# One-hot matrices of a group built by two comparisons of 512 columns instead of one of 1024

### What does this kernel compute?

```python
edge_index = jnp.stack([src, dst])
h = jnp.maximum(_layernorm(x, axis=-1), 0.0)
x = x + _L0_gnn_ref(h, L0_gnn_weight, src, dst, edge_type_16)   # relation weights, segment_sum
h = jnp.maximum(_layernorm(x, axis=-1), 0.0)
x = x + _L1_gnn_ref(h, edge_index, L1_gnn_W_l, L1_gnn_b_l, L1_gnn_W_r)   # mean of the neighbours
h = jnp.maximum(_layernorm(x, axis=-1), 0.0)
x = x + _L2_gnn_ref(h, edge_index, edge_attr_32, ...)   # edge MLP, segment_sum, node MLP
h = jnp.maximum(_layernorm(x, axis=-1), 0.0)
x = x + _L3_gnn_ref(h, edge_index, edge_type_8, ...)   # attention over incoming edges
```

### What was edited?

The comparison of 128x1024 in `onehots` becomes two of 128x512, one after the other, each over four slots. The semaphore is raised by the second alone. The fourth layer is untouched.

```diff
             def onehots(g, b):
 
-                V.tensor_tensor(oh[:, b], iota_n[:].unsqueeze(1).broadcast_to([P, SG, P]), drel[:, g * SG:(g + 1) * SG].unsqueeze(2).broadcast_to([P, SG, P]),
-                                ALU.is_equal).then_inc(s("oh"), 1)
+                for j in range(0, SG, SG // 2):
+                    last = V.tensor_tensor(oh[:, b, j:j + SG // 2], iota_n[:].unsqueeze(1).broadcast_to([P, SG // 2, P]),
+                                           drel[:, g * SG + j:g * SG + j + SG // 2].unsqueeze(2).broadcast_to([P, SG // 2, P]), ALU.is_equal)
+                last.then_inc(s("oh"), 1)
```

### Where does the old version spend its time?

How to read it: one execution, slowest core, us unless ns; L and a number is a source line. 1 busy time by engine, 2 the same in 40 slices (tenths; PEclk the granted TensorE clock), 3 DMA queues, 4 the chain that set the end, 5 groups by cost and what they waited for, 6 DMA issues and landing times.

```text
span 2173.0 us, 27985 instructions
## 1 busy us (share of the span) xinstructions
PE 1499.0 (69%) x8443; PEld 1336.2 (61%) x8443; DVE 1063.7 (49%) x2433; ACT 486.9 (22%) x1153; POOL 1472.2 (68%) x1509
## 2 busy tenths in 40 slices
PE   6584333343579998856889898888867566657683
PEld 3254333333579998856788887787725446656583
DVE  6774111111478977725333323333366774555677
ACT  4100000000079988701110000010232211111110
POOL 5777777777377777770777777777147777777740
PEclk9765555555579988956655555556667876656686
DMA  8533131312112221111333333333064332323220
GB/s 279 191 81 102 26 103 27 84 40 60 26 34 46 46 45 41 41 27 31 70 67 65 63 69 63 63 67 66 13 228 138 86 87 76 80 73 82 67 63 15
DMA packets 159863, 159.27 MB, mean 73 GB/s; under 512 B 108361, under 2 KB 111993, under 8 KB 158748
## 3 DMA queue, kind: packets, MB, share of 16 engines
q1 hardware_dynamic: 111372, 89.07, 14.4%
q0 software_dynamic: 48352, 68.42, 14.3%
HBM read 118.71 MB, written 46.06 MB: 76 GB/s over the span
## 4 chain that ended last, share of the span: by engine, by line
POOL 58%; issue 19%; PE 11%; DVE 6%; DMA 3%; SPq 1%; ACT 1%; POOLq 0%; DVEq 0%; ACTq 0%
POOL flat L583 58%; PE ps L1369 4%; PE ps L1391 2%; DMA table<-flat 2%; PE ps L1344 1%; DVE flat L825 1%; PE ps L1644 1%; PE ps L1319 1%; PE ps L1356 1%; PE ps L1328 1%; DVE oh L785 1%; DMA flat<-table,flat 0%; DVE var L665 0%; PE ps L1514 0%; PE ps L1588 0%
## 5 line engine op out<-in xcount | busy, mean ns | idle before, releaser
L583 POOL DMA_INDIRECT flat<-table,flat x1061 | 1048.7, 988 | 405.6 <-issue 321.4
L1391 PE MATMUL ps<-flat,oh 128*128 x1664 | 310.4, 364 | 314.3 <-DMA flat<-table,flat 286.5
L1391 PEld LDWEIGHTS ps<-flat,oh 128*128 128x128 f32 x1664 | 294.4, 275 | 340.9 <-issue 338.7
L785 DVE TENSOR_TENSOR oh<-iota_n,drel 128x1024 f32<-128x1024 f32 x156 | 190.8, 1224 | 562.9 <-PE ps L1391 372.0
L583 POOL DMA_INDIRECT flat<-table,tile_idx x359 | 349.5, 973 | 112.4 <-issue 109.1
L1356 PE MATMUL ps<-msg,oh 128*128 128x64 f32 x832 | 187.4, 419 | 65.0 <-ACT msg L1212 65.0
L1356 PEld LDWEIGHTS ps<-msg,oh 128*128 128x128 f32 x832 | 178.2, 325 | 73.5 <-issue 73.5
L1369 PE MATMUL ps<-uvT,flat 128*128 128x192 bf16 x2200 | 209.3, 261 | 15.7 <-ACT flat L1194 15.1
L1369 PEld LDWEIGHTS ps<-uvT,flat 128*128 128x128 bf16 x2200 | 202.1, 106 | 21.6 <-issue 15.8
L1514 PEld LDWEIGHTS ps<-uvT,ohT 128*128 128x128 f32 x832 | 192.5, 317 | 17.8
L825 DVE TENSOR_SCALAR flat<-flat,iota_node 128x512 bf16<-128x512 f32 x330 | 190.8, 578 | 10.9
(11 more groups left out here) (320 smaller groups left out, 1421.2 us busy)
## 6 DMA issues: line engine op xcount, KB each, us to landing
table<-flat SPq DMA_DIRECT2D x52, 512.0 KB, 4.8
drow<-slot_node SPq DMA_DIRECT2D x104, 256.0 KB, 3.5
flat<-table,flat POOLq DMA_INDIRECT x1061, 2.5
flat<-edge_attr_by_slot SPq DMA_DIRECT2D x52, 128.0 KB, 3.8
edge_attr_padded<-edge_attr SPq DMA_DIRECT2D x1, 6250.0 KB
flat<-table,tile_idx POOLq DMA_INDIRECT x359, 2.6
flat<-tile_source SPq DMA_DIRECT2D x22, 256.0 KB, 3.3
edge_attr_by_slot<-flat SPq DMA_DIRECT2D x2, 2048.0 KB, 6.9
```

The source lines that it names most:

```text
L583: nc.gpsimd.indirect_dma_start(dest(t % PLACES), None, table, at_).then_inc(tile_gat[k % TRING], 16)
L785: V.tensor_tensor(oh[:, b], iota_n[:].unsqueeze(1).broadcast_to([P, SG, P]), drel[:, g * SG:(g + 1) * SG].unsqueeze(2).broadcast_to([P, SG ...
L1391: last = T.matmul(acc[:, bass.ds(n[j] * pitch + shift, width)], oh[:, b % 2, j, :], got[:, bass.ds(place[j], width)], start=False, stop=Tr ...
```

### How long did it take before?

| | |
|---|---|
| time, median of 3 runs | 2181.24 us (2177.1 to 2183.3) |
| the profiled execution | 2174.79 us, span 2173.0 us |
| mean granted TensorE clock | 0.663 |
| TensorE busy | 1499.0 us (69%) |
| VectorE busy | 1063.7 us (49%) |
| ScalarE busy | 486.9 us (22%) |
| GpSimd busy | 1472.2 us (68%) |
| chain of waits | GpSimd 58%, issue 19%, TensorE 11%, VectorE 6%, DMA 3% |

### What did the forecast say?

The prediction took GpSimd issuing gathers, 58% of the chain of waits, to pace most of the kernel. Its terms summed to 1 - 6 - 3 + 4 = -4 us, giving 2177 us, range 2168 to 2188.

### Faster or slower?

Faster: a run takes 0.53% less time than it did.

| | before | halves |
|---|---|---|
| time, median of 16 runs each, taken in turns | 2176.83 us | 2167.03 us |
| ratio, 95% interval | | 0.9947 [0.9929, 0.9965] |
| the profiled execution, span | 2173.0 us | 2161.8 us |
| VectorE busy | 1063.7 us | 1075.4 us |
| GpSimd busy | 1472.2 us | 1462.5 us |

The change makes the kernel 0.53% faster: by the ratio 11.5 us of 2177, with an interval of 7.6 to 15.5 us. The two medians alone differ by 9.8 us. VectorE became 11.7 us busier and GpSimd 9.7 us less busy, though it issues the same 1509 instructions.

What follows compares the result with a forecast made beforehand.

Steps and rivals of the forecast that it cites:

- The mechanism: Gathers started during a one-hot wait for its end; a shorter instruction lets go earlier, if GpSimd gets in between halves.
- strongest way to slower: VectorE holds on between adjacent halves: nothing gained, up to 0.1 us added at most of 156 one-hots; about 2190 us.
- the +4 for gathers that meet the end of a one-hot: All three layers: the second half holds such gathers up to 0.1 us later, over some 50 meetings; plus 4 us.
- the -3 of the mean layer: Mean layer: the same stall is met at some six one-hots, and halves shorten it; minus 3 us.
- Opening of the first layer (its first 12 groups), -6: First layer's opening: some 12 one-hots cost the full 0.9 us, with halves about 0.4; minus 6 us.
- VectorE in the chain of the mean layer's picks: Mean layer's first 130 us: about ten one-hots stand in the chain, each pair 0.1 us longer; plus 1 us.

Runs made afterwards that it cites:

- quarters: Each whole 1024-column one-hot comparison of the kernel before became four of 256 columns everywhere; 2162.89 us, ratio 0.9935 [0.9911, 0.9958].

### Why the direction was right and the size wrong

**The measured outcome and its main cause.** Cutting each 1024-column comparison, which makes the one-hot of a group, in two made the kernel 0.53% faster (ratio 0.9947 [0.9929, 0.9965]; medians 2176.83 and 2167.03 us), because GpSimd's gathers, which pace most of the first two layers, wait less for VectorE. A gather that starts while a one-hot is already running stops and goes on only when that VectorE instruction ends. What it takes beyond its usual 0.945 us is called its stall. Before, 100 gathers lost 35.9 us so; with halves 126 lost 25.9 us, the longest stall 0.47 us in place of 1.01. The first layer ended 4.25 us earlier and the mean layer got 4.5 us shorter, at the same mean granted TensorE clock in the first (0.58) and nearly the same in the second (0.80 and 0.81). Halves in the first layer's first 12 groups alone gave 0.9971 [0.9957, 0.9985], halves in the mean layer alone 0.997 [0.9951, 0.9989], each where its halves were.

**The mechanism was forecast, and the traces bear it out but for one condition.** The prediction read from two rows that a gather needs something about 0.13 us after its start that a one-hot holds until its end. In the trace before, 83 gathers were stalled by over 0.05 us on a one-hot, and all of them went on within 0.02 us of its end. With halves 115 were, of which 98 went on at the end of a second half and 16 at the end of a first, again to within 0.02 us. The condition that the prediction lacked is which of the two came first. In the trace before, every gather so stalled had started at least 0.09 us after the one-hot. Where the one-hot started between 0.04 us before the gather and 0.13 us after it, the gather took its usual 0.94 us in all 28 cases, though the one-hot was running 0.13 us into it:

```profile
408.81 0.95 POOL L583 DMA_INDIRECT flat<-table,flat  x1 [0.30 <-issue]
408.92 1.23 DVE L785 TENSOR_TENSOR oh<-iota_n,drel 128x1024 f32<-128x1024 f32 x1 [6.23 <-PE ps L1391]
```

The longest stall seen in all kernels was 1.05 us with pieces of 1024 columns, 0.47 with 512 and 0.29 with 256. The Trainium skill describes such a lock ("SBUF — State Buffer", section "SBUF: two separate sides"): VectorE and GpSimd share a pair of ports to SBUF, an exclusive lock that an instruction keeps to its end; VectorE takes it in a two-port mode, or with two SBUF inputs against a GpSimd instruction that reads SBUF. The traces agree as far as the one-hots go: comparisons of two SBUF operands stalled 100 of the 134 gathers that had one running 0.13 us after their start, while additions with one operand in PSUM (line 963 before) stalled none of 48. That the thing held is this port was not tested by itself. The traces differ from the page in one thing: it has the lock go to whichever starts first for its whole instruction. Here 98 one-hots of the kernel before started 0.13 to 0.8 us into a gather of 0.94 us and took 1.21 to 1.23 us as ever. Only the five that started from 0.04 us before a gather to 0.01 us after it took longer, 1.25 to 1.30 us; which suggests that a gather holds what both need only for a moment near its start.

**The rival fell.** The prediction's strongest way to slower was that VectorE doesn't let go between adjacent pieces. It does: a gather that started 0.15 us after the one-hot took 1.89 us before and 1.34 us with halves. No run took the wait away altogether, with a comparison of a form that stalls no gather.

**The sum was 1 - 6 - 3 + 4 = -4 us, and the median landed 1 us below the range of 2168 to 2188.** The prediction gave 0.60 to a change within 0.3% and only 0.27 to what came, a kernel faster by more. Two terms of the sum failed, the +4 for gathers that meet the end of a one-hot and the -3 of the mean layer. Term by term, by the two traces:

- Opening of the first layer (its first 12 groups), -6: its stalls fell by 5.3 us (10.1 to 4.8), the whole first layer's by 4.6, and its end came 4.25 us earlier. The term was a little too high: ten one-hots, and not twelve, held a gather for over 0.75 us. With the stalls halved, VectorE itself, with 7.25 us per group, stands in the chain where GpSimd did. The chain of the kernel with halves:

```profile
140.11 1.28 DVE oh L786 x2
141.39 2.40 DVE ohT L803 x4
143.79 0.02 issue
143.81 3.62 DVE flat L809
```

- Mean layer, -3: its length fell by 4.5 us (5.05 with the halves there alone). The prediction took six stalls from 0.9 to 0.4 us each. In the trace seven of over 0.6 us, 5.6 us together, were gone, and the gathers that came in their place brought no more: all other stalls of the layer summed to 11.6 us before, and all its stalls to 11.5 with halves.
- Gathers that meet the end of a one-hot, +4: this is the term that failed most. It was put at 50 meetings with up to 0.1 us each. The rest of the first layer and the third layer together went from 8.7 to 9.7 us of stalls, 1 us more, and the third layer's length stayed (574.17 and 574.25 us). The short stalls, under 0.2 us, did grow there, from 46 with 2.9 us to 72 with 5.9 us. But the same stretches also held eight stalls of 0.4 to 1.0 us, which the prediction didn't count: stalls of over 0.2 us fell from 5.8 to 3.8 us and gave two of these three back.
- VectorE in the chain of the mean layer's picks (its start, where tiles taken by matrix products in place of gathers set the pace), +1: the pair is 0.06 us longer and not 0.1, which on some ten groups makes 0.6 us.

With the measured sizes (-5.3, +1 and -4.5, the last with the longer pair in it) the sum is about -8.8 us; the traces have -8.7 us at the fourth layer's start, inside the interval of 7.6 to 15.5 us. What of the timed difference lies beyond 8.7 us (1.1 us by the medians, 2.8 by the ratio) is not explained; the fourth layer's own length varies by over 6 us between profiles of the same code. The level moved too: the kernel before had a median of 2181.24 us over 3 runs and 2176.83 over 16. Of the 10.0 us by which the forecast of 2177 was too high, 4.4 are this shift, and 5.6 the change's own size.

**What the whole cost, and why it didn't show.** VectorE became 11.7 us busier for a gain of about that size. It idled 562.9 us before the one-hots, so the longer pair is paid only where the picks pace the mean layer. In that stretch shorter stalls are worth little. Gathers took over the chain of the mean layer at 739.22 us before and only at 810.39 us with halves. That fits the 108 gathers, and not 104, that had been issued between 600 and 740 us: gathers that are further ahead leave the pace to the picks for longer.

### What carries over to other kernels?

Where GpSimd issues the gathers that pace a stage, look at how long each gather takes and not only at how many there are. One of 0.945 us that sometimes took 1.3 to 1.9 us was here waiting for a VectorE instruction. Cutting that instruction paid here, even at 0.06 us more VectorE time for each, as VectorE had idle time in the stretches that gathers pace. The stall can be priced from the trace before anything is built: duration less the undisturbed one, summed over all gathers by the VectorE instruction that runs at that moment, and by layer. The sum has to be taken over all the stalls, also those outside the stretch one has in mind, since the prediction went wrong by the ones it didn't count. It is taken by layer, since only a stage that the gathers pace gives the time back. A gain in one stage ends where the next engine takes over its pace.

### What did the runs show that I had not expected?

- When a gather meets the one-hot can count for as much as the length of the piece. Pieces of 896 and 128 columns gave the first layer fewer stalls (6.5 us) than equal halves (8.2), though one of their long pieces held a gather for 0.92 us in the third layer. That is one profile each, and two profiles of the same code in that layer had 12.8 and 13.4 us.
- With shorter pieces more gathers were stalled: 100 with wholes, 126 with halves, 133 with quarters, so the sum fell only from 35.9 to 25.9 and 24.9 us, where the longest stall fell from 1.01 to 0.47 and 0.29.
- Which VectorE instructions stall a gather is not a matter of length. In the trace before, the bf16-to-f32 comparison of line 791 (one operand from SBUF, 0.77 us) stalled 77 of the 85 gathers that had it running 0.13 us after their start, by 10.9 us in all. That wait is left as it was. The f32-to-bf16 comparison of line 825 (0.58 us) stalled none of 155, and the 3.6 us reduction of line 807 none of 35.
